# A Pool queue of 32 scatters that waits for the last projection job

## The chip, the cores and the metric

One core of a Trainium2 chip. The metric is device microseconds of one execution; three executions of the kernel before were timed. The profile and its trace come from a further execution, taken by the hardware profiler; times in it count from the start of its span.

## The reference

The input `x` is 2 sequences of 1024 tokens of 256 elements (2048 tokens). It is normalised by a layer norm without scale; call this `xn`. Two things are computed from `xn` and added to `x`:

- attention with 16 heads of 16 elements, an ALiBi bias by head and a causal mask: `qkv = xn @ qkv_w.T + qkv_b`, softmax of the scores, weighted sum of V, and a projection by `out_w`, `out_b`
- a mixture of experts: a router of 16 experts picks 2 for each token (sigmoid scores plus a bias); `routed` sums, over the two, the weight times `silu(x @ gate) * (x @ up) @ down` of the expert; a shared expert of the same form (width 128) is added for all tokens

```python
x = x + attn(layernorm(x)) + ffn(layernorm(x))
comb = zeros((T, E)).at[arange(T)[:, None], selected].add(top_scores)
for e in range(E):
    g, u = split(x @ experts_gate_up[e]); routed += comb[:, e:e+1] * (silu(g) * u @ experts_down[e])
```

## The kernel before, in words

Each engine has a program of its own, written out by hand; they meet by semaphores. There is no planner around the change: the order of the work on an engine is the order of its program, and a wait holds up all that stands behind it on that engine.

**Projection jobs (TensorE, L1140 to L1189).** `JOBS` (L366 to L370) is a list of 46 jobs, each of which writes one of the eight PSUM banks, `bank(n % 8)`: 6 jobs for the weights, 8 for the transposed tokens, 1 for the bias of Q and K, 2 for the output weights, 4 for the router's logits, 1 for the router's transpose, and then eight groups of two Q/K jobs (`qk`, 6 matmuls of 512 columns each, L1180 and L1120) and one V job (`v`, 12 matmuls of 256 columns, L1185 and L1120). So a group is 24 matmuls, and the last job is a V job. Each job's last matmul adds 1 to `s_job`. A job waits until VectorE has freed the bank eight jobs back (`s_free`, L1143). `NJ` is 46.

**What the jobs feed.** For a `qk` job ScalarE makes the first bf16 part (L701), VectorE the remainder (L864), ScalarE the second part (L707), VectorE the third (L828), and SP stores the three parts to DRAM (L458). The parts lie in a ring of six (`RING`), so ScalarE waits for the store six `qk` jobs back (L700). For a `v` job VectorE alone waits, for `s_job`, and copies it out with its bias (L872). Between these, VectorE works out the route: scores and choices (L898 to L910), ranks, and at L939 `slot_i`, the row in the sorted order of each of the 2 x 2048 choices (`s_slot`).

**The sorted tokens.** The experts work on tokens sorted by expert, in 48 tiles of 128 rows (`NT`) in DRAM (`xsd`, sorted_tokens). Rows that no token fills are zero: SP clears all of it with 12 stores (L438, `s_clear`). Pool scatters the tokens: 32 indirect DMAs (L585), 16 tiles of 128 tokens times 2 choices, 1 KB a row, each with its own 128 places from `slot_i`. The source is `xn`, made long before. Each adds to `s_scat`.

**Pool's program around the change** (L541 to L669): setup of the attention's bias rows (L562 to L578), the waits for `s_slot` and `s_clear` (L581, L582), the 32 scatters, two copies of V (`copy_v`, L590) when all banks are free, eight loads of the Q and K rows of head group 0 (`load_piece`, L397 and L406) behind `s_g1` of the shared expert, the output bias added to `x_sb` (L609, four pieces), and, when all tiles are stored, the gathers of the experts' outputs (L619).

**SP's program around the change** (L446 to L506): the experts' down weights and five experts' gate and up weights (L448, L450), the 16 stores of parts (L458), a wait for all of these, the other eleven experts' gate and up weights (L463, 2816 KB), the wait for all scatters (L466), the loads of the first four sorted tiles (`load_tile`, L469), waits for the shared expert and the last freed bank (L477, L478), and then for every tile a load (L469), a store (L473) and a piece of the rows of groups 1 to 3 (L397, L406). SP is the only engine that waits for `s_scat`.

**Behind the jobs on TensorE**: the shared expert (four chunks of 512 tokens: gate and up by L1120, down by L1195; ScalarE's tanh at L736, VectorE's products at L977 and L982, its sums at L973), the 48 expert tiles (two transposes at L1216, gate and up at L1225, the transposed hidden rows at L1233, down at L1241; some first scores of the attention between), and then the attention, eight groups of four heads (L1302 to L1330), and the output projection (L1352). VectorE works out the tiles' experts (L944 to L946) between its last V copy and the shared expert.

Of the kernel before, what the change touches and what calls it, by code (L numbers as in the profile page):

```python
# [148 lines left out]
def build(nc, x, qkv_w, qkv_b, out_w, out_b, slopes, gate_w, ebias, sg_w, su_w, sd_w, e_gu, e_dn,  # L149
          c_ident, c_perm, c_bf, c_pos, c_coef, c_last, c_row, y):  # L150
    ctx = ExitStack()
    with ctx:
# [3 lines left out]
        def sem(name):  # L156
            return ctx.enter_context(nc.semaphore(name))
# [133 lines left out]
        s_job = sem("job_ready")  # L291
# [85 lines left out]
        NJ, NQK = len(JOBS), len(QKJ)  # L377
# [31 lines left out]
        def _(sp):  # L409
# [43 lines left out]
            for i in range(NQK):  # L453
                _, fc, tc = JOBS[QKJ[i]]
                side, g0 = fc // 2, tc // 2 * 4 + fc % 2 * 2
                cols = slice(tc % 2 * CH, (tc % 2 + 1) * CH)
                sp.wait_ge(s_res, i + 1)
                sp.dma_start(qkd[side, :, g0:g0 + 2, :, :, cols].rearrange("n g d j s -> (g d j) n s"),  # L458
                             parts[:, i % RING, :, :]).then_inc(s_parts[i % RING], DMA)
# [81 lines left out]
        def _(pool):  # L541
# [38 lines left out]

            pool.wait_ge(s_slot, 1)  # L581
            pool.wait_ge(s_clear, NT // 4 * DMA)  # L582
            for t in range(TT):
                for k in range(K_TOP):
                    g_.indirect_dma_start(out=xsd, out_offset=bass.IndirectOffsetOnAxis(ap=slot_i[:, k, t:t + 1], axis=0),  # L585
                                          in_=xn[:, t, :], in_offset=None).then_inc(s_scat, DMA)
# [823 lines left out]
```

## Time and profile before

| | us |
|---|---|
| timed runs, median of 3 (lowest, highest) | 478.92 (474.28, 480.23) |
| profiled execution: span, first to last instruction | 496.7 |
| TensorE busy in the span (matmuls) | 435.9 (88%) |
| VectorE, ScalarE, Pool busy | 324.2, 248.6, 181.3 |

The profile gives the profiled execution's span and no other time of it. The timed median is 17.8 us below that span. In the rows PE is TensorE, PEld its weight loads, DVE VectorE, ACT ScalarE, POOL GpSimd, SP SyncE; a q behind an engine's name is its sequencer, which issues DMAs. Times are microseconds from the span's start, L numbers are lines of the kernel. "Idle before" is the time that an engine did nothing just ahead of an instruction, with what ended it: a DMA, another engine's line, "issue" (nothing that the profile shows) or "remote" (another core or a queue that can't be named).

### The profile page before, as it was taken

The page shows a single profiled execution, that of the slowest core. Times are in us where ns is not written, and L with a number is a line of the kernel's source. Part 1 is how long each engine was busy: PE and PEld are TensorE (multiplying, and loading weights), DVE is VectorE, ACT ScalarE, POOL GpSimd, SP SyncE. Part 2 cuts the span into 40 slices and gives each one's busy share as a digit, 9 for nine tenths or more (in the row PEclk, how much of TensorE's full clock was granted, in tenths as well). Part 3 has the DMA queues.
Part 4 walks back from the last instruction along what each step waited for, and adds up shares of the span by engine and source line. Part 5 has one row for each costly group of instructions (what it writes and reads, how often), then busy time and mean ns, then how long its engine had stood idle before and what let it go on. Part 6 is the DMA issues. An engine that isn't in the chain of part 4 may idle for free.

```text
span 496.7 us, 8349 instructions
## 1 busy us (share of the span) xinstructions
PE 435.9 (88%) x2973; PEld 256.1 (52%) x2973; DVE 324.2 (65%) x602; ACT 248.6 (50%) x567; POOL 181.3 (37%) x200
## 2 busy tenths in 40 slices
PE   3588963489699999998999999999999999999896
PEld 3447842267477667774444344444444444434444
DVE  2869761184457566678875867758687676872366
ACT  1632240130233334334766767667676676766650
POOL 2290677412700000001888887876110100920000
PEclk9799995599999999999999999999999999999999
DMA  8887994168989995434218339173160300002122
GB/s 260 171 355 270 368 326 169 63 214 258 199 181 240 221 247 155 128 96 137 62 46 158 74 73 160 45 130 45 35 114 2 78 18 3 1 2 50 39 69 84
DMA packets 50489, 66.41 MB, mean 134 GB/s; under 512 B 12433, under 2 KB 43285, under 8 KB 48883
## 3 DMA queue, kind: packets, MB, share of 16 engines
q1 hardware_dynamic: 45667, 55.18, 42.1%
q0 software_dynamic: 3680, 10.31, 8.3%
q8 instruction: 24, 0.39, 0.4%
q10 hardware_dynamic: 1104, 0.41, 0.3%
q14 instruction: 14, 0.11, 0.1%
HBM read 39.30 MB, written 27.25 MB: 134 GB/s over the span
## 4 chain that ended last, share of the span: by engine, by line
PE 63%; DVE 15%; DMA 7%; ACT 5%; another core or an unknown queue 5%; issue 4%; SPq 1%; DVEq 0%; ACTq 0%
PE ps L1330 14%; PE ps L1314 11%; PE ps L1302 11%; PE ps L1225 7%; DVE mx L1055 6%; DMA x_in<-sorted_tokens 5%; PE ps L1241 4%; PE ps L1317 3%; PE ps L1303 2%; PE ps L1352 2%; PE ps L1216 2%; DMA x_sb<-x 2%; PE ps L1172 2%; ACT pt L778 2%
## 5 line engine op out<-in xcount | busy, mean ns | idle before, releaser
L778 ACT ACTIVATE pt<-ps 128x512 f32<-128x512 f32 (+3 forms) x384 | 166.7, 492 | 75.3 <-PE ps L1317 48.5
L1055 DVE TENSOR_REDUCE mx<-ps 128x1 f32<-128x384 f32 (+6 forms) x189 | 153.8, 863 | 48.7 <-PE ps L1303 47.3
L1330 PE MATMUL ps<-pt,vg 128*32 128x512 f32 (+3 forms) x768 | 71.9, 492 | 0.0
L619 POOL DMA_INDIRECT yg<-sorted_outputs,slot_i x32 | 32.3, 1011 | 104.4 <-DMA sorted_outputs<-y_out 96.0
L1314 PE MATMUL ps<-qk 111*128 111x512 bf16 (+3 forms) x192 | 54.6, 328 | 3.1 <-ACT pt L778 1.6
L1314 PE MATMUL ps<-qs,ks 111*128 111x512 bf16 (+3 forms) x192 | 55.1, 327 | 0.8
L1225 PE MATMUL ps<-w_gu,hx 128*128 x192 | 52.1, 395 | 3.3 <-issue 1.6
L1302 PE MATMUL ps<-qk 108*128 108x512 bf16 (+3 forms) x192 | 50.2, 328 | 2.7 <-DVE mx L1055 2.2
L1317 PE MATMUL ps<-cbf 128*128 128x128 bf16 x256 | 52.2, 220 | 0.0
L1303 PE MATMUL ps<-cbf 128*128 128x128 bf16 x224 | 46.4, 220 | 0.0
L751 ACT ACTIVATE hx<-ps 128x384 f32<-128x384 f32 (+1 forms) x48 | 22.9, 478 | 40.0 <-PE ps L1216 38.3
L1018 DVE COPY y_out<-ps 128x256 f32<-128x256 f32 x48 | 20.4, 424 | 33.8 <-PE ps L1241 33.6
L585 POOL DMA_INDIRECT sorted_tokens<-xn,slot_i x32 | 31.7, 991 | 24.3 <-DVE slot_i L939 14.9
L1302 PE MATMUL ps<-ks,qs 108*128 108x512 bf16 (+3 forms) x144 | 37.7, 328 | 2.2 <-DVE mx L1055 1.2
L1225 PEld LDWEIGHTS ps<-w_gu,hx 128*128 128x128 f32 x192 | 33.2, 193 | 9.3 <-issue 6.1
L1330 PEld LDWEIGHTS ps<-pt,vg 128*32 128x32 f32 x768 | 19.7, 109 | 34.5 <-issue 23.5
L590 POOL COPY vg<-v_sb 128x512 f32<-128x512 f32 x8 | 5.5, 697 | 83.9 <-PE ps L1330 71.5
L635 POOL TENSOR_SCALAR yg<-yg,gates 128x256 f32<-128x256 f32 x32 | 30.2, 945 | 5.8 <-DMA yg<-sorted_outputs,slot_i 4.7
L1241 PE MATMUL ps<-w_dn,hx 128*128 x96 | 30.8, 403 | 0.9 <-ACT hx L751 0.9
L1314 PEld LDWEIGHTS ps<-qk 111*128 111x128 bf16 x192 | 17.8, 98 | 25.2 <-ACT pt L778 10.2
L1303 PEld LDWEIGHTS ps<-cbf 128*128 128x128 bf16 x224 | 21.8, 97 | 13.4
L701 ACT ACTIVATE parts<-ps,qkb 128x512 bf16<-128x512 f32 x16 | 10.9, 682 | 34.4 <-remote 23.1
(177 smaller groups left out, 695.1 us busy)
## 6 DMA issues: line engine op xcount, KB each, us to landing
sorted_tokens<-y_out SPq DMA_DIRECT2D x12, 512.0 KB, 5.0
qk_parts<-parts SPq DMA_DIRECT2D x16, 384.0 KB
x_in<-sorted_tokens SPq DMA_DIRECT2D x48, 128.0 KB, 4.9
sorted_outputs<-y_out SPq DMA_DIRECT2D x48, 128.0 KB, 3.0
qk<-qk_parts SPq DMA_DIRECT2D x8, 384.0 KB
w_gu<-e_gu SPq DMA_DIRECT2D x1, 2816.0 KB
x_sb<-x SPq DMA_DIRECT2D x4, 512.0 KB, 9.4
w_dn<-e_dn SPq DMA_DIRECT2D x1, 2048.0 KB
```

The costliest lines, as they stand in the source:

```text
L585: g_.indirect_dma_start(out=xsd, out_offset=bass.IndirectOffsetOnAxis(ap=slot_i[:, k, t:t + 1], axis=0), in_=xn[:, t, :], in_offset=None). ...
L619: g_.indirect_dma_start(out=yg[:, n % 4, :], out_offset=None, in_=ysd, in_offset=bass.IndirectOffsetOnAxis(ap=slot_i[:, k, t:t + 1], axis= ...
L635: g_.tensor_scalar(yg[:, n % 4, :], yg[:, n % 4, :], gates[:, k, t:t + 1], None, ALU.mult).then_inc(s_gw, 1)
L778: sc.activation(pt[:, s % 4, j, lo:CH], bank(n % 3)[:, lo:CH], ACT.Exp).then_inc(s_exp, 1)
L1055: last = v.reduce_max(dst, src, axis=AX.X)
L1225: ins = te.matmul(bank(2 + w, 2 * F), hx[:, 1 - w, 1 + c, :], w_gu[:, bass.ds(e, 1), c, :].rearrange("p o f -> p (o f)"), start=c == 0, st ...
L1241: te.matmul(bank(4 + w, D), hx[:, w, 0, :], w_dn[:, bass.ds(e, 1), :].rearrange("p o f -> p (o f)"), start=True, stop=True).then_inc(s_dn, 1)
L1302: te.matmul(ps[:, at + c:at + e], q, k_buf[g % NBUF][0:K_MAX, j, c:e], start=True, stop=e < w)
L1303: ins = te.matmul(ps[:, at + w - P:at + w], idb, mask_q, start=False, stop=True)
L1314: ins = te.matmul(out[:, lo:CH], k_buf[g % NBUF][0:K_EXP, j, kb * P:(kb + 1) * P], q_buf[g % NBUF][0:K_EXP, j, qc * CH + lo:(qc + 1) * CH] ...
L1317: ins = te.matmul(out[:, lo:lo + P], idb, mask_k, start=False, stop=True)
L1330: ins = te.matmul(ps[32 * j:32 * j + 32, OUT_BANK * CH + lo:(OUT_BANK + 1) * CH], vg[:, par, kb, j, :], pt[:, s % 4, j, lo:CH], start=kb = ...
```

## The change

One wait more on Pool, ahead of the 32 scatters: all 46 jobs have to be made on TensorE. `s_job` reaches 46 when the last V job's last matmul is done.

```diff
@@ -580,6 +580,7 @@
             pool.wait_ge(s_slot, 1)
             pool.wait_ge(s_clear, NT // 4 * DMA)
+            pool.wait_ge(s_job, NJ)
             for t in range(TT):
                 for k in range(K_TOP):
                     g_.indirect_dma_start(out=xsd, out_offset=bass.IndirectOffsetOnAxis(ap=slot_i[:, k, t:t + 1], axis=0),
```

## Rows read from the trace of the kernel before

**Rows 1.** Timeline of Pool (start, us, engine, line, what, [idle before])
```profile
52.36 1.25 POOL L585 DMA_INDIRECT sorted_tokens<-xn,slot_i  x1 [14.86 <-DVE slot_i L939]
...
92.55 0.96 POOL L585 DMA_INDIRECT sorted_tokens<-xn,slot_i  x1 [0.30 <-issue]
105.93 1.82 POOL L590 COPY vg<-v_sb 128x512 f32<-128x512 f32 x2 [12.42 <-DVE v_sb L872]
120.47 1.63 POOL L406 DMA_DIRECT2D qs<-qk_parts  x3 [12.71 <-PE ps L1120]
```

**Rows 2.** Windows: busy time of each engine, granted clock, DMA share
```profile
core 0: us, PE busy (x) PEld busy (x) DVE busy (x) ACT busy (x) POOL busy (x), PEclk, DMA share, GB/s
52.00:68.00 16.00, 16.00 (x94) 14.11 (x93) 11.99 (x20) 7.95 (x13) 12.02 (x12) 1.00 1.08 377
68.00:97.00 29.00, 9.91 (x23) 5.59 (x22) 4.98 (x8) 2.41 (x4) 19.68 (x20) 0.59 0.46 159
95.00:100.00 5.00, 3.37 (x11) 2.71 (x11) 2.25 (x4) 2.47 (x5) 0.00 (x0) 0.50 0.00 0
97.00:106.00 9.00, 8.52 (x37) 7.32 (x38) 7.32 (x12) 5.84 (x10) 0.07 (x1) 0.80 0.46 155
```

**Rows 3.** Timeline of TensorE's matmuls, 61 to 134 us
```profile
61.41 0.40 PE L1120 MATMUL ps<-xh,wl 128*128 128x512 f32 x1
...
64.16 0.28 PE L1120 MATMUL ps<-wh,xl 128*128 128x256 f32 x1
...
65.47 0.28 PE L1120 MATMUL ps<-wh,xh 128*128 128x256 f32 x1
65.59 0.40 PE L1120 MATMUL ps<-xh,wl 128*128 128x512 f32 x1
...
70.85 0.28 PE L1120 MATMUL ps<-wh,xl 128*128 128x256 f32 x1 [1.70 <-issue]
71.58 0.36 PE L1120 MATMUL ps<-wl,xh 128*128 128x256 f32 x1 [0.46 <-issue]
72.26 0.28 PE L1120 MATMUL ps<-wh,xh 128*128 128x256 f32 x1 [0.32 <-issue]
73.67 0.57 PE L1120 MATMUL ps<-wh,xl 128*128 128x256 f32 x1 [1.13 <-issue]
75.78 0.37 PE L1120 MATMUL ps<-wl,xh 128*128 128x256 f32 x1 [1.54 <-issue]
...
101.06 0.28 PE L1120 MATMUL ps<-wh,xh 128*128 128x256 f32 x1
...
124.14 0.60 PE L1216 MATMUL ps<-ident,x_in 128*128 128x128 f32 x4
...
133.56 0.44 PE L1216 MATMUL ps<-ident,x_in 128*128 128x128 f32 x2 [2.10 <-DMA x_in<-sorted_tokens]
```

**Rows 4.** Waits of TensorE, 40 to 135 us (total, times, longest)
```profile
PE ps L1120 <- issue: 19.3, 18, 2.2
```

**Rows 5.** Timeline of VectorE
```profile
62.79 0.75 DVE L864 SCALAR_TENSOR_TENSOR part_r<-ps,qkb,parts 128x512 f32<-128x512 f32 x1 [3.47 <-issue]
...
65.55 0.68 DVE L872 TENSOR_TENSOR v_sb<-ps,vb 128x512 f32<-128x512 f32 x1
66.15 0.74 DVE L864 SCALAR_TENSOR_TENSOR part_r<-ps,qkb,parts 128x512 f32<-128x512 f32 x1
...
95.39 0.69 DVE L872 TENSOR_TENSOR v_sb<-ps,vb 128x512 f32<-128x512 f32 x1 [16.05 <-remote]
...
105.19 0.68 DVE L872 TENSOR_TENSOR v_sb<-ps,vb 128x512 f32<-128x512 f32 x1
```

**Rows 6.** Timeline of SP's issues, and the loads of L469, 100 to 140 us
```profile
108.37 0.37 SPq L463 DMA_DIRECT2D w_gu<-e_gu  x1
108.79 21.07 SPq L469 DMA_DIRECT2D x_in<-sorted_tokens  x8
...
DMA to landing us min/median/max: 3.4/6.3/10.5
```

## The prediction

> **What bounds the kernel now.** I read the busy times by stage first, then the waits of the stage around the change, then the timelines of TensorE, VectorE, Pool and SP there. Behind some 135 us the kernel is the expert tiles and then the attention, both full of TensorE work, and the edit touches neither; it can only move the moment at which the first sorted tile reaches TensorE. So the question is what sets that moment, and it has three candidates: the scatter (32 indirect DMAs of Pool), the projections with the shared expert on TensorE, and the weights.
>
> Pool issues its 32 scatters from 52.36 to 92.55 + 0.96 = 93.5 us [rows 1]. Nothing is moved between 95 and 100 us, so they have landed by 95.0 [rows 2]. SP, the only one that waits for them (L466), gets there at 108.8 us [rows 6]: in this execution the scatter has 13.8 us to spare. TensorE transposes the first tile at 124.1 us, right behind the shared expert, and waits for the loads behind it until 133.6 [rows 3].
>
> What makes TensorE so late is a stretch in the projections. From 52 to 68 us it is busy 16.00 of 16 us; from 68 to 97 it is busy 9.9 of 29, at a granted clock of 0.59 [rows 2]. The rows of that stretch name no releaser, only "issue": 19.3 us in 18 waits [rows 4]. One matmul comes every 0.7, 1.4 or 2.1 us [rows 3], in the middle of jobs that have no wait inside. And the others learn late of what is done: the sixth V job's twelve matmuls run from 64.16 to 65.59 us (first and last are shown), and VectorE, which waits for that job alone, copies it out, its sixth such copy, at 95.39, after 16 us of "remote" [rows 3, 5]. It ends just when the scatter has ended.
>
> Is that stretch in the timed runs? At full pace a group of two Q/K jobs and a V job takes 65.59 - 61.41 = 4.18 us [rows 3]; the group that begins at 65.59 is the last but one, so the last ends at 65.59 + 2 x 4.18 = 73.95 us and not at 101.3. VectorE needs 66.15 - 62.79 = 3.36 us for a group [rows 5]: its last V copy would start at 62.79 + 4 x 3.36 + (65.55 - 62.79) = 78.99 instead of 105.19, which is 26.2 us earlier. From that copy to the first tile's transpose it is now 124.14 - 105.19 = 18.95 us, so TensorE would be ready at 97.9. The scatter's 95.0 plus the shortest load of a tile, 3.4 us [rows 6], is 98.4. Without the stretch the tiles therefore begin at 98.4, 25.7 us earlier, and the span would be 496.7 - 25.7 = 471.0. The median of the timed runs is 478.92, 17.8 us below the profiled span. The stretch is the only place in the trace with time that no engine, transfer or semaphore explains and that is long enough to make up this difference; what lies around a span can only add to the timed side. So I take the stretch to be in the profiled execution alone, or nearly so. At most 478.9 - 471.0 = 7.9 us of it can be in the timed runs if they are otherwise as the profile shows.
>
> The Trainium skill (NOTIFIC — the notification-queue block, 7.1 Overflow: three behaviours, one of which stalls the engine) says that the block that writes trace records can hold up the engine that produces them. The row agrees as far as it goes: only TensorE, with the most instructions, crawls, weight loads and matmuls alike; no run shown so far tells it apart from a stall of another origin.
>
> **The change part by part.** One wait is added ahead of Pool's 32 scatters: all 46 jobs done on TensorE. Nothing is removed.
>
> The wait itself costs Pool nothing but time. Queued behind it on Pool are the 32 scatters, two copies of V, the eight loads of the first group's rows and four additions of the output bias [rows 1]. Who waits: SP at L466, and behind that all tile loads, stores and row loads of the other groups; TensorE through the tile loads. The V copies are first used in the attention. The eight row loads now begin 3.6 us before the first tile's transpose; they would begin 115.1 + 1.8 = 117.0 us, 3 us before it: the same order, so I cost them at nothing; their bound is a loss of 2.9 us, the median load of 6.3 us in place of the shortest of 3.4 [rows 6].
>
> The scatter's start goes from 52.36 to 73.95 us, by 21.6 us. Its length stays: 12 of the 32 fall in the 15.6 us up to 68, with DMA full, the other 20 in the 25.5 us behind it, with DMA half empty [rows 1, 2], 1.30 and 1.28 us each, so the pace is Pool's own. Landed: 95.0 + 21.6 = 116.6. First tile loaded: 120.0. Before, without the stretch, it is 98.4, and nothing else is late there: TensorE is ready at 97.9. So the 21.6 us stand on the path in full; of the 22 us in which TensorE would wait, none can be filled, since the tile phase is next in its program order.
>
> The late expert weights (2816 KB, L463) are issued when the last stores have landed: some 83 us instead of 108.4 [rows 6], and they have 35 us until the tiles; no cost, as before.
>
> TensorE idle for 22 us starts again at the lower clock. The nearest row is 97 to 106 us, granted 0.80 behind the stretch [rows 2]: 9 x 0.20 / 0.50 = 3.6 us at the lower level of 1.2 GHz, which loses 1.8 us of work at 2.4. Bounds 0 and 1.8; I take 1.8, the row as it is.
>
> Does the projection become faster without the scatter beside it? The ring of six part stores waits on transfers, and DMA is full from 52 to 68 us [rows 2]; at most 12 of the 32 scatters (1.6 MB) lie in it, of 377 x 16 = 6.0 MB, so up to 4.2 us of transfer go. But TensorE is busy in all of these 16 us, and a job needs its bank eight jobs later: the last job, a V job of 1.43 us that begins at 72.5, needs the bank of a job that VectorE has read by 62.79 + 2 x 3.36 + 0.75 = 70.3 [rows 5]. I take 0, with a gain of 4.2 us as the other end. The Trainium skill (DMA: Bandwidth & Descriptors, Issuing engines are not separate DMA queues) says that transfers started by Pool and by SP share the same 16 DMA engines and interleave. It speaks against my forecast: if the stores set the pace, the sum would be 498 rather than 502.
>
> Sum: 21.6 + 1.8 = 23.4 us; 478.9 + 23.4 = 502.3, in round numbers 502. Its own range: from 492, if 7.9 us of the stretch are in the timed runs and go (478.9 + 21.6 - 7.9 = 492.6), to 508 with slow first loads and the edges of the estimate.
>
> **Rivals.** First, on the other side: the stretch is real in the timed runs too, the scatter's traffic makes it, and the change ends it. Its place is TensorE from 68 to 97 us. Then the tiles begin at 124.1 before and 120.0 after, 4.1 us earlier: 474.8. If the wait for the loads until 133.6 goes with it, up to 10 us: 469. It decides if TensorE's first transpose was later than 120 us in the timed runs. For it: the stretch ends with the scatter. Against it: the timed runs are 17.8 us shorter than the span, and the crawl starts 16 us behind the scatter's first DMA. Even so the gain is small, since 42.6 us of scatter now stand behind the projections.
>
> Second: the stretch is real and moves on with the scatter, 16 us behind its start, so at 90 us, into the shared expert. TensorE then has some 8 us of work left when the scatter has landed at 116.6 to 119: about 127 against 124.1, +3 us: 482.
>
> Third: the wait does nothing, because Pool comes there later anyway. The rows exclude it: Pool starts at 52.36, released by the slots [rows 1], 22 us before the last job can end.
>
> **How the numbers follow.** The likeliest case, 502, has 0.66; a part of the stretch in the timed runs (492.6) 0.09; above 508 0.04. The first rival has 0.10 at 474.8 and 0.04 at 469, the second 0.07. About 2% (9.6 us) is what a measurement of this kernel can tell from no change. Slower by over 2%: 0.66 + 0.09 + 0.04 = 0.79; within 2%: 0.10 + 0.07 = 0.17; faster: 0.04. The range 481 to 508 leaves out 0.14 below and 0.04 above.
>
> **What the changed profile would show.** The first L585 near 74 us (76 would still do), the last near 114. In the projections no more "issue" waits of L1120, and L872's last copy near 79 us. SP's L469 first issued near 117, and TensorE's L1216 waiting some 20 us for tile loads. The expert tiles' step stays as it is. The profiled span can come out near 493 or, if the crawl returns in the shared expert, up to 500, so that spans before and after look alike where the times differ by 20 us. Wrong would be: L585 beginning at 100 us (the stretch has another cause than the scatter), or a timed gain, which would mean that timed runs have the stretch.

## The result, and the profile after

The changed kernel takes 494.42 us (median of 4 runs, 493.46 to 496.17), the kernel before 478.88 (474.28 to 480.23): a ratio of 1.0338, 95% interval 1.0285 to 1.0392. That is 15.5 us slower. The forecast was 502 with a range of 481 to 508; the direction and the main path came true (the scatter behind the projections holds up the first tile), the size was 23.4 us by the sum and is 15.5. Two executions at a lower granted clock, one of the kernel before (695.74 us at 0.56) and one of the changed kernel with its row loads later (564.87 us at 0.74), are left out of all times and ratios below.

The profiled execution of the changed kernel has a span of 492.6 us. Each timed run is listed with its span, and the time is 1.8 to 1.9 us above it (494.38 and 492.6). So the first profile of the kernel before, with 496.7, shows an execution that took some 498.5 us by the same difference, longer than any of the runs timed beside it.

The rows of the changed kernel that answer to those of before; its line numbers from L583 on are higher by one. First the timeline of Pool, beside [rows 1]:

```profile
74.27 1.25 POOL L586 DMA_INDIRECT sorted_tokens<-xn,slot_i  x1 [37.54 <-PE ps L1121]
...
114.15 0.96 POOL L586 DMA_INDIRECT sorted_tokens<-xn,slot_i  x1 [0.30 <-issue]
...
116.22 1.64 POOL L406 DMA_DIRECT2D qs<-qk_parts  x3
```

The timeline of SP, beside [rows 6], and that of TensorE's matmuls, beside [rows 3]:

```profile
82.76 0.37 SPq L463 DMA_DIRECT2D w_gu<-e_gu  x1
116.58 14.62 SPq L469 DMA_DIRECT2D x_in<-sorted_tokens  x8
```
```profile
73.06 0.28 PE L1121 MATMUL ps<-wh,xh 128*128 128x256 f32 x1
...
95.52 1.99 PE L1196 MATMUL ps<-wsd,hsh 128*128 128x256 f32 x8 [0.41 <-DVE hsh L983]
121.99 0.66 PE L1217 MATMUL ps<-ident,x_in 128*128 128x128 f32 x2 [24.48 <-DMA x_in<-sorted_tokens]
```

Pool now stands idle until TensorE has made the last job (released by L1121) and then issues its 32 scatters at the old pace. SP's first tile load follows 1.5 us behind the last of them. TensorE has finished the shared expert at 97.5 us and waits 24.5 us for the first tile: the new wait is where the prediction put it. The crawl of [rows 3, 4] is absent: the projections have no issue wait, and VectorE's last V copy is at 78.31, where [rows 5] had it at 105.19.

### The profile page after: what moved, and what is told of

Same layout as the page of the kernel before. It is cut to its first block, busy times and chain, and to the rows that moved or that the text cites. A ratio compares the mean times of both kernels' runs of the same rounds, so it can differ in the third digit from the quotient of the medians.

```text
span 492.6 us, 8349 instructions
## 1 busy us (share of the span) xinstructions
PE 430.0 (87%) x2973; PEld 253.3 (51%) x2973; DVE 323.4 (66%) x602; ACT 249.0 (51%) x567; POOL 180.4 (37%) x200
## 4 chain that ended last, share of the span: by engine, by line
PE 73%; DVE 10%; POOL 6%; DMA 4%; issue 4%; ACT 2%; SPq 1%; POOLq 0%
PE ps L1331 14%; PE ps L1315 11%; PE ps L1303 11%; PE ps L1226 10%; PE ps L1121 7%; POOL sorted_tokens L586 6%; DVE mx L1056 6%; PE ps L1242 4%; PE ps L1318 3%; PE ps L1217 2%; PE ps L1353 2%; PE ps L1304 2%; DMA x_sb<-x 2%; PE ps L1255 2%; PE ps L1173 2%
## 5 line engine op out<-in xcount | busy, mean ns | idle before, releaser
L1226 PE MATMUL ps<-w_gu,hx 128*128 x192 | 53.2, 402 | 2.5 <-issue 2.2
L1217 PE MATMUL ps<-ident,x_in 128*128 128x128 f32 x96 | 19.6, 288 | 25.9 <-DMA x_in<-sorted_tokens 25.9
L1009 DVE SCALAR_TENSOR_TENSOR te_h<-te_h,ps 128x128 f32<-128x128 f32 x48 | 13.3, 277 | 27.2 <-ACT te_h L747 27.2
L1315 PEld LDWEIGHTS ps<-qk 111*128 111x128 bf16 x192 | 17.8, 98 | 25.2 <-ACT pt L779 10.2
```

The lines of the kernel that those rows point to most:

```text
L1226: ins = te.matmul(bank(2 + w, 2 * F), hx[:, 1 - w, 1 + c, :], w_gu[:, bass.ds(e, 1), c, :].rearrange("p o f -> p (o f)"), start=c == 0, st ...
L1315: ins = te.matmul(out[:, lo:CH], k_buf[g % NBUF][0:K_EXP, j, kb * P:(kb + 1) * P], q_buf[g % NBUF][0:K_EXP, j, qc * CH + lo:(qc + 1) * CH] ...
```

## The experiments

Eight runs follow. Each ratio is to the kernel before, timed beside it on the same chip; the medians of the kernel before in its three batches lie between 478.3 and 478.9, so times of different batches may be subtracted to about 0.6 us. Each profile shows one execution. The shared expert ends between 94.9 and 98.4 us in those with a scatter, so a difference of 2 or 3 us in that moment is not read as an effect.

**The kernel before, profiled a second time** (no edit).

> The kernel before, unchanged, profiled once more. In its first profile TensorE crawled from 68 to 97 us and the span was 496.7 us; the timed median was 478.9. Theory A (the long crawl belongs to that one execution; the timed runs have little of it): the span of this profile is under 482 us and L1120's issue waits are under 10 us. Rival B (the crawl is as long in every execution): a span near 497 again, with about 19 us of issue waits, and the timed runs differ from spans for another reason.

Timed 478.95 (ratio 1.0012, interval 0.998 to 1.0043); the profiled run took 478.08 us with a span of 476.2. Windows, and the timelines of TensorE, Pool and SP:

```profile
core 0: us, PE busy (x) PEld busy (x) DVE busy (x) ACT busy (x) POOL busy (x), PEclk, DMA share, GB/s
68.00:76.00 8.00, 7.22 (x42) 6.18 (x42) 7.73 (x13) 5.50 (x10) 6.17 (x7) 1.00 0.99 330
82.00:98.00 16.00, 14.65 (x56) 11.57 (x56) 8.17 (x13) 1.19 (x2) 13.26 (x19) 0.89 0.96 313
98.00:107.60 9.60, 0.01 (x1) 0.04 (x1) 3.62 (x11) 0.00 (x0) 6.67 (x5) 0.63 1.02 175
```
```profile
95.80 1.99 PE L1195 MATMUL ps<-wsd,hsh 128*128 128x256 f32 x8 [0.40 <-DVE hsh L982]
107.59 0.66 PE L1216 MATMUL ps<-ident,x_in 128*128 128x128 f32 x2 [9.80 <-DMA x_in<-sorted_tokens]
```
```profile
51.50 1.25 POOL L585 DMA_INDIRECT sorted_tokens<-xn,slot_i  x1 [15.07 <-DVE slot_i L939]
...
92.65 0.96 POOL L585 DMA_INDIRECT sorted_tokens<-xn,slot_i  x1 [0.30 <-issue]
...
94.72 1.64 POOL L406 DMA_DIRECT2D qs<-qk_parts  x3
```
```profile
83.56 0.37 SPq L463 DMA_DIRECT2D w_gu<-e_gu  x1
97.54 18.29 SPq L469 DMA_DIRECT2D x_in<-sorted_tokens  x8
```

TensorE is busy 7.22 of 8 us from 68 to 76 and 14.65 of 16 from 82 to 98, where it crawled before, beside the same scatter. Both profiles hold 8349 instructions, so the crawl is no gap in the record. It belongs to that one execution; theory A stands and rival B falls. The rows show something else, which the crawl had covered: TensorE is ready at 97.8 us and still waits 9.8 us for a tile. SP issues the first tile load 3.9 us behind the last scatter's end (93.61 to 97.54), and its first transpose comes 10 us behind that; in the changed kernel these are 1.5 and 5.4 us. While TensorE waits, the DMA share is 1.02: the DMA engines are busy with other transfers. From 97.54 to 107.59 us Pool's queue, which then holds only the row loads, moves 1.41 of the 1.76 MB.

**No scatter at all.** The experts work on rows of zero; the routed part of the output is left out so.

```diff
-            for t in range(TT):
-                for k in range(K_TOP):
-                    g_.indirect_dma_start(out=xsd, out_offset=bass.IndirectOffsetOnAxis(ap=slot_i[:, k, t:t + 1], axis=0),
-                                          in_=xn[:, t, :], in_offset=None).then_inc(s_scat, DMA)
-            sp.wait_ge(s_scat, K_TOP * TT * DMA)
+            sp.wait_ge(s_clear, NT // 4 * DMA)
```

> The kernel before without its 32 scatters; SP waits for the clearing of the sorted rows instead, and the experts work on rows of zero. Theory A (the start of the tiles is set about equally by the shared expert at 97.9 us and by the scatter at 98.4; no crawl in timed runs): within 1 us of before, 478. Theory B (the scatter makes TensorE crawl in timed runs by some 6 us): 470 to 474. Whatever the time, L1120 has no issue waits if the scatter makes them, and some if it does not.

467.82 us (ratio 0.9794, interval 0.9737 to 0.9851). TensorE's first transpose:

```profile
94.95 0.60 PE L1212 MATMUL ps<-ident,x_in 128*128 128x128 f32 x4
```

Both numbers are missed: it is faster than either theory said, and not by A's reason or B's. In the second profile with the scatter and in this one without it TensorE's projections have no issue waits. Of the 12.6 us between 94.95 and 107.59, 2.8 are TensorE being ready earlier, which is within what profiles differ by there, and 9.8 the wait for the tile. So in the kernel before the tiles start when the load behind the scatter has landed, and not when the shared expert ends. How much of the 9.8 us is the scatter and how much the load, this run does not tell; the last three do.

**Half of the scatters behind the wait.** The scatters of the second choices are left out, and the rows stay zero.

```diff
             pool.wait_ge(s_job, NJ)
             for t in range(TT):
-                for k in range(K_TOP):
+                for k in range(1):
-            sp.wait_ge(s_scat, K_TOP * TT * DMA)
+            sp.wait_ge(s_scat, TT * DMA)
```

> The changed kernel with the scatters of the first choice alone (16 instead of 32; the rows of second choices stay zero). Theory A (the scatter of 42 us behind the projections is what the change put on the path): 16 scatters of 1.27 us less, so 20 us off, until TensorE's shared expert is the bound at 97 us: 474 to 476. Rival C (the loss is made elsewhere, by row loads and tile loads that collide, or by the clock behind the pause): within 3 us of the changed kernel, 491 to 495.

475.84 us, 18.6 below the changed kernel, for 16 x 1.27 = 20.3 us less of scattering; the first transpose is at 101.9 instead of 122.0. As theory A has it; rival C, which had nearly all of the loss elsewhere, falls.

**The wait at the 37th job.**

```diff
-            pool.wait_ge(s_job, NJ)
+            pool.wait_ge(s_job, R0 + 16)
```

> The changed kernel with its wait set to 37 jobs instead of 46, the fifth V job, at about 60.6 us. The scatter then starts some 8.3 us later than in before and 13.7 us earlier than in the changed kernel. Theory A: the start of the tiles follows the scatter, 494.4 - 13.7 = 480.7. Theory B (crawl whenever the scatter runs beside projections or the shared expert): the crawl comes back in part, 484 to 488, with issue waits of L1120. Rival C: no difference from the changed kernel, 494.

482.43 us (ratio 1.0088, interval 1.0054 to 1.0122), 1.7 above theory A's number, with no issue waits of the projections: theory B's crawl did not come. The scatter starts at 62.6. From there to the changed kernel's 74.3 are 11.7 us, and they cost 12.0. From the 51.5 of before to 62.6 are 11.1, and they cost 4.1. So behind some point each microsecond of delay costs one, and ahead of it something else takes up the larger part. The profiles show where: from the kernel before to this one, the first tile load is issued 8.0 us later (97.54 to 105.55), but the first transpose comes only 2.8 us later (107.59 to 110.41), since the load takes 4.9 us and not 10.05.

**The wait in the middle of the scatters.**

```diff
-            pool.wait_ge(s_job, NJ)
             for t in range(TT):
+                if t == TT // 2:
+                    pool.wait_ge(s_job, NJ)
```

> The changed kernel with its wait between the 16th and the 17th scatter, so that half of them go early and half behind the last job. Theory A (only the moment counts at which the last scatter has landed): the last one ends near 74.3 + 20.3 = 94.6 us, as in the kernel before (93.6), so the time is that of before, 477 to 480, though the wait is there in full. Rival D (the stop on Pool, or scattering beside the shared expert, costs by itself): clearly over 481.

477.61 us (ratio 0.9983, interval 0.9948 to 1.0017): no difference from before. Pool meets the wait when it is all but met: it idles 0.62 us there, where it idles 0.30 between any two scatters. The last scatter is issued at 93.94:

```profile
73.33 0.96 POOL L587 DMA_INDIRECT sorted_tokens<-xn,slot_i  x1 [0.30 <-issue]
74.91 0.96 POOL L587 DMA_INDIRECT sorted_tokens<-xn,slot_i  x1 [0.62 <-PE ps L1122]
```

The same wait costs nothing where it does not move the end of the scatter, as theory A has it. Rival D is hardly tested: Pool stops for 0.3 us more than usual, and its second half scatters beside the shared expert as in the kernel before.

**What the kernel before loses at its tile loads.** Pool's eight row loads of group 0 are put behind the landing of the first four tiles, in the kernel before and in the changed one:

```diff
+            pool.wait_ge(s_xin[3], DMA)
             for piece in range(LOADS):
                 load_piece(pool, 0, piece)
```

> The kernel before, with Pool's eight row loads of head group 0 behind the landing of the first four sorted tiles. In the kernel before they are issued from 94.7 us, 2.8 us ahead of the first tile load (97.5), which takes 10 us to its transpose at 107.6. Theory E (these row loads stand in the tile loads' way in the kernel before and hide there some 5 us of what the change should cost): first transpose at 100 to 103 us; the time 472 to 476, if the tiles behind do not pay it back. Rival F (the tile loads are slow for another reason, such as the late expert weights): first transpose still at 106 or later, time unchanged.

> The changed kernel with the same edit. There the row loads are issued from 116.2 us, 0.4 us ahead of the first tile load (116.6), which takes 5.4 us. Theory E: little to win, first transpose at 119 to 121 us instead of 122.0; time 490 to 494, so that the distance to the kernel before with the same edit grows from 16 to about 19 us. Rival F: unchanged, 494, and the distance stays 16.

In the kernel before the edit gives 474.29 us (ratio 0.9906, interval 0.9873 to 0.9938): 0.9% below the kernel before. TensorE is ready at 98.4 us and its first transpose is at 99.8 instead of 107.6, 2.1 us behind the first tile load's issue. Timelines of SP and TensorE:

```profile
97.64 7.74 SPq L469 DMA_DIRECT2D x_in<-sorted_tokens  x8
```
```profile
99.79 0.76 PE L1217 MATMUL ps<-ident,x_in 128*128 128x128 f32 x4 [1.42 <-DMA x_in<-sorted_tokens]
```

In the changed kernel it gives 495.36 us (median of three; ratio to before 1.0318, interval 1.0224 to 1.0411), no clear difference from 494.42; the first transpose is at 119.8 instead of 122.0:

```profile
119.78 1.25 PE L1218 MATMUL ps<-ident,x_in 128*128 128x128 f32 x4 [24.21 <-DMA x_in<-sorted_tokens]
```

With the row loads behind the first tiles in both, the added wait costs 495.36 - 474.29 = 21.1 us and not 15.5, and moves the first transpose by 20.0 us and not 14.4. Theory E stands, though two of its numbers are missed by a little (495.36 against 490 to 494, a distance of 21 and not 19): the row loads ahead of the tile load hid 5.6 us of the change's cost. Rival F falls: the late weights are where they were, and the load takes 2.1 us. The 7.8 us that the edit wins at the first transpose became 4.6 in the time; a later tile now comes late, with a wait of 3.5 us at 116.3, while the row loads move.

**The late weights behind the first tile loads.**

```diff
-            sp.dma_start(w_gu[:, 0:E_LATE, :, :], e_gu[0:E_LATE].rearrange("e (c p) f -> p e c f", p=P)
-                         ).then_inc(s_wgu, DMA)
             sp.wait_ge(s_scat, K_TOP * TT * DMA)
             for k in range(4):
                 load_tile(k, k)
+            sp.dma_start(w_gu[:, 0:E_LATE, :, :], e_gu[0:E_LATE].rearrange("e (c p) f -> p e c f", p=P)
+                         ).then_inc(s_wgu, DMA)
```

> The kernel before, with the late expert weights (2816 KB, L463) issued behind the first four tile loads and not at 83 us. One look at the moment when SP issues the first tile load. Theory G (the late weights beside the last scatters hold up their landing: 3.9 us from the last scatter's issue to the first tile load in the kernel before, 1.5 us in the changed kernel): first tile load at 95 to 95.6 us, 1.5 us behind the last scatter. Rival: still 3.5 to 4 us behind it. The time itself will be longer, some 485, as the experts now wait for their weights.

489.08 us in one execution, as the experts wait for weights. Timelines of Pool, SP and TensorE:

```profile
93.53 0.96 POOL L584 DMA_INDIRECT sorted_tokens<-xn,slot_i  x1 [0.30 <-issue]
```
```profile
96.01 1.76 SPq L466 DMA_DIRECT2D x_in<-sorted_tokens  x4
```
```profile
101.29 0.66 PE L1215 MATMUL ps<-ident,x_in 128*128 128x128 f32 x2 [5.82 <-DMA x_in<-sorted_tokens]
```

The first tile load follows 1.5 us behind the last scatter's end (94.49), as in the changed kernel, not 3.9. Theory G stands: beside the late weights the last scatters land later. This is one execution, but the other profiles agree: it is 1.5 us in the four others in which the weights have landed before the last scatter's end, and 2.2, 3.9 and 4.4 us in the three in which they land behind it. The weights have a second effect. Pool starts the row loads 1.1 us behind the last scatter's end in both kernels, whether it has landed or not, so a late landing lets them get further ahead of the tile load: 2.8 us ahead in the kernel before, 0.4 here (95.60 and 96.01). The first tile load takes 5.3 us here instead of 10.05, with the row loads in their old place. In the kernel before, these weights (issued at 83.6) and the end of the scatter fall together; in the changed kernel the weights are through 20 us before the scatter ends.

## Why the prediction was right in its direction and too large in its size

*The crawl is in the profiled execution alone.* Right. The second profile of the kernel before has none of it, and its span of 476.2 goes with a time of 478.08. The reason given, that the timed runs were 17.8 us shorter than the span, was enough. But the 7.9 us that its sum left open (478.9 - 471.0) and allowed the crawl at most were a sign of something else: 1.8 us lie between span and time, and the second profile's span is 5.2 us above 471.0 without any crawl, since its first tile comes later than the sum has it. What made the crawl stays open: it was not seen again in the eight later profiles of these experiments, of which five scatter beside the projections at least in part, so the scatter alone does not make it. The Trainium skill's rule on a trace block that holds up its producer (NOTIFIC — the notification-queue block, 7.1 Overflow: three behaviours, one of which stalls the engine) is neither shown nor excluded by these runs. Both rivals, which needed the crawl in the timed runs, fall with it.

*The scatter's start moves by 21.6 us, its length stays.* Right: the start goes from 51.50 to 74.27, by 22.8, and from first to last issue it is 41.2 us before and 39.9 after. The last job ends at 73.3 (73.95 forecast), the last V copy starts at 78.6 before and 78.3 after (78.99), and TensorE is ready at 97.8 and 97.5 (97.9).

*Before, the first tile comes at 98.4, and nothing else is late there.* This is the step that failed. The first transpose is at 107.59, 9.2 us later. Two terms were mis-sized. "Landed by 95.0" was read from the execution with the crawl, in which the late weights had not yet been issued (108.37 in [rows 6]); with the weights beside it, SP goes on at 97.54 (2.5 us). So the late weights, put at "no cost, as before", do cost the kernel before, and the change frees it of that. "The shortest load of a tile, 3.4 us" is 10.05 (6.6 us), because the row loads begin 2.8 us ahead of it. The prediction set the row loads beside the first transpose, found the same order before and after, and cost them at nothing. But in the execution that it read SP had issued the tile loads 11.7 us ahead of them (108.79 and 120.47, [rows 1, 6]), and in one without the crawl they are ahead of the tile load. The change shrinks that lead to 0.4 us, and the load to 5.4 us. Other profiles agree: with a lead of 0.4 us the first tile load takes 4.7 us (half of the scatters) and 4.9 (the wait at the 37th job), with 1.1 us it takes 6.6 (the wait in the middle). The bound given for this, a loss of 2.9 us, had too small a size and lay on the wrong side: the change gains 4.6 us here. With the row loads out of the way the first tile comes at 99.8 us, near the 98.4 of the sum, but in part by luck: the load is issued at 97.64 and not 95.0, and takes 2.1 us and not 3.4.

After the change, 120.0 was forecast and 121.99 measured: SP's load at 116.58 as forecast (116.6), the load itself 2 us longer. So the first transpose moves by 121.99 - 107.59 = 14.4 us and not by 21.6: the scatter starts 22.8 us later and is 1.3 shorter, lands 2.5 faster behind its end, and the load is 4.6 shorter (22.8 - 1.3 - 2.5 - 4.6 = 14.4).

*The lower clock costs 1.8 us.* From the first transpose to the last tile's down product it is 2.0 us longer after the change (103.6 against 101.7), and from there to the end the two profiles agree (267.0). In the first 10 us of the tiles the granted clock is 0.67 before and 0.56 after:

```profile
107.60:117.60 10.00, 7.90 (x27) 5.56 (x28) 1.47 (x5) 2.47 (x7) 3.61 (x2) 0.67 0.25 70
```
```profile
122.00:132.00 10.00, 7.60 (x23) 5.20 (x24) 1.15 (x4) 2.31 (x7) 7.82 (x4) 0.56 1.07 175
```

That is 6.6 and 8.8 us at 1.2 GHz, a difference of 2.2 us, which loses 1.1 us of work at 2.4. So the clock explains about half of it; it is less than 1.8 us because the clock had fallen while TensorE waited before the change as well (0.63 from 98 to 107.6 us). The other 0.9 us is not settled. That the total is near the forecast 1.8 is in part luck. Together: 14.4 + 2.0 = 16.4 us, the difference of the two spans (492.6 - 476.2); the timed medians differ by 15.5.

*Projections without the scatter beside them gain nothing.* Right at the place that counts here: the last V copy is 0.3 us earlier. The Trainium skill's sentence that transfers of Pool and SP share 16 engines (DMA: Bandwidth & Descriptors, Issuing engines are not separate DMA queues) did bear on this case, but elsewhere than I weighed it: at the landing of the last scatters beside the weights and at the tile load behind the row loads, where the windows show a DMA share of 0.96 and 1.02.

## What to carry to other kernels

A wait costs what it does to the moment at which the last of the work behind it is done; the same wait in the middle of the queue cost nothing here, since it was all but met when Pool came to it. Before a delay is priced, everything that will be in flight around the new moment has to be set beside what is in flight around the old one, with distances and not only the order. And when a profiled span is well above the timed runs, take a second profile before rows of the odd stretch go into a sum.

## What was not expected of the hardware

One execution in which TensorE took 29 us for 23 matmuls, of which 24 take 4.18 us at full pace, with matmuls 0.7, 1.4 and 2.1 us apart and a V copy 30 us behind its job's last matmul [rows 2, 3, 5], where it follows by some 6 us in other profiles, and no sign of it in nine later profiles. A tile load of 128 KB that takes 2.1 us to its first use with no row loads ahead takes 10 us when eight row loads of 1.7 MB in all have begun 2.8 us ahead of it from another engine.
